# Attention with a layer norm and a feed-forward branch: ScalarE's program written out, the ring of three score banks counted over the whole run

**Trace summary.** How to read it: one execution, slowest core, us unless ns; L and a number is a source line. 1 busy time by engine, 2 the same in 40 slices (tenths; PEclk the granted TensorE clock), 3 DMA queues, 4 the chain that set the end, 5 groups by cost and what they waited for, 6 DMA issues and landing times.

```text
span 1735.1 us, 44670 instructions
## 1 busy us (share of the span) xinstructions
PE 1692.8 (98%) x15044; PEld 928.3 (54%) x15044; DVE 1519.9 (88%) x2770; ACT 1377.8 (79%) x2683; POOL 202.0 (12%) x346
## 2 busy tenths in 40 slices
PE   5999999989999999999999999999999999999998
PEld 5899888867444444444444444444444444444443
DVE  7655666566899999999999999999999999999991
ACT  5655665554688888888888888888888889888887
POOL 2111011100011010111101011101011110111011
PEclk9999999999899999999999999999999999999999
DMA  4344434443211111212112121112121111212110
GB/s 153 109 129 145 130 117 130 136 136 98 67 51 58 45 57 52 64 51 57 57 45 63 56 60 46 57 45 62 56 61 46 57 57 49 67 51 58 45 36 14
DMA packets 79073, 124.54 MB, mean 72 GB/s; under 512 B 11488, under 2 KB 47712, under 8 KB 78944
## 3 DMA queue, kind: packets, MB, share of 16 engines
q1 hardware_dynamic: 76640, 114.21, 22.4%
q0 software_dynamic: 2304, 8.39, 1.6%
HBM read 70.65 MB, written 50.86 MB: 70 GB/s over the span
## 4 chain that ended last, share of the span: by engine, by line
PE 74%; ACT 1%; issue 0%; POOL 0%; ACTq 0%; DVE 0%
PE ps_out L1070 31%; PE ps_scores L1050 22%; PE ps_maxima L177 17%; PE ps_maxima L1085 2%; PE ps_maxima L1078 1%; ACT probs L936 1%; POOL out L923 0%; POOL Y L919 0%; POOL o_norm L907 0%; ACT o_t L957 0%; ACTq L100 0%; ACT turned L950 0%; DVE rec L1001 0%
## 5 line engine op out<-in xcount | busy, mean ns | idle before, releaser
L987 DVE TENSOR_REDUCE max_halves<-ps_maxima 128x1 f32<-128x512 f32 x2008 | 1224.5, 680 | 15.9 <-PE ps_maxima L177 9.1
L936 ACT ACTIVATE probs<-ps_scores 128x512 f32<-128x512 f32 x2048 | 1078.5, 599 | 146.0 <-PE ps_scores L1050 140.5
L1050 PE MATMUL ps_scores<-q_stack,k_stack 50*128 50x512 f32 x2048 | 729.3, 443 | 9.4 <-ACT probs L936 8.2
L177 PE MATMUL ps_maxima<-k_stack,q_stack 48*128 48x512 f32 x2008 | 676.7, 442 | 0.0
L1070 PE MATMUL ps_out<-probs,v_tile 128*17 128x344 f32 (+3 forms) x8192 | 593.6, 385 | 0.0
L1050 PEld LDWEIGHTS ps_scores<-q_stack,k_stack 50*128 50x128 f32 x2048 | 331.1, 185 | 267.9 <-ACT probs L936 195.5
L177 PEld LDWEIGHTS ps_maxima<-k_stack,q_stack 48*128 48x128 f32 x2008 | 317.2, 186 | 145.4 <-DVE max_halves L987 139.8
L1070 PEld LDWEIGHTS ps_out<-probs,v_tile 128*17 128x17 f32 x8192 | 163.4, 96 | 267.8 <-issue 228.3
L414 ACT ACTIVATE hf<-psA,b1c 128x512 f32<-128x512 f32 x128 | 88.6, 692 | 143.3 <-PE psA L640 142.3
L899 POOL CAST max_hi<-max_neg 16x128 fp32r<-16x128 f32 x63 | 17.6, 280 | 908.2 <-ACT max_neg L943 908.2
L562 DVE TENSOR_TENSOR hl<-hf,hh 128x512 fp32r<-128x512 f32 x128 | 84.1, 686 | 14.2 <-ACT hh L415 13.9
(11 more groups left out here) (84 smaller groups left out, 1009.8 us busy)
## 6 DMA issues: line engine op xcount, KB each, us to landing
qk_parts<-qk_st SPq DMA_DIRECT2D x128, 256.0 KB
q_stack<-qk_parts SPq DMA_DIRECT2D x128, 128.0 KB
k_stack<-qk_parts SPq DMA_DIRECT2D x128, 128.0 KB
v_pairs<-v_st SPq DMA_DIRECT2D x16, 544.0 KB, 6.8
v_tile<-v_pairs SPq DMA_DIRECT2D x64, 136.0 KB
xin<-x SPq DMA_DIRECT2D x16, 512.0 KB, 6.9
q_stack<-qk_parts SPq DMA_DIRECT2D x128, 64.0 KB
k_stack<-qk_parts SPq DMA_DIRECT2D x128, 64.0 KB
```

What stands on the lines that cost most here:

```text
L177: return nc.tensor.matmul(bank, q_stack[rows, qt * P:(qt + 1) * P], k_stack[rows, kh * BANK:(kh + 1) * BANK], start=True, stop=True)
L936: nc.scalar.activation(pr[:, t % NP, s, :], sc[:, score_bank(j, 4 * t + s), :], ACT.Exp, scale=1.0 / D ** 0.5).then_inc(probs_ready, 1)
L987: nc.vector.tensor_reduce(mpart[:, j % 2, s:s + 1], mx[:, max_bank(j, n), :], AX_X, ALU.max).then_inc(maxima_taken, 1)
L1050: nc.tensor.matmul(sc[:, score_bank(j, s), :], ks[r][rows, kt * P:(kt + 1) * P], qs[r][rows, qh * BANK:(qh + 1) * BANK], start=True, stop= ...
```

**Old kernel.**

| what | value |
| --- | --- |
| time, median of 3 runs (lowest to highest) | 1735.05 us (1734.02 to 1738.03) |
| the profiled execution: its own time / its span | 1736.85 us / 1735.1 us |
| TensorE (PE) busy over the span | 1692.8 us, 98%, 15044 matmuls |
| VectorE (DVE) | 1519.9 us, 88%, 2770 instructions |
| ScalarE (ACT) | 1377.8 us, 79%, 2683 instructions |
| in 458 to 1700 us (1242 us): TensorE / VectorE / ScalarE busy | 1233.72 / 1219.60 / 1103.57 us |
| granted TensorE clock, mean over the span | 0.991 of full speed |
| score matmuls (L1050) | x2048, 443 ns mean |
| exponentials (L936) | x2048, 599 ns mean |
| row maxima (L987) | x2008, 680 ns mean |

**Computes.**

```python
def reference(L0_attn_x, L0_attn_Wq, L0_attn_Wk, L0_attn_Wv, L0_ffn_W1, L0_ffn_b1, L0_ffn_W2, L0_ffn_b2):
    # x is (8, 1024, 256) float32; 16 heads of 16 columns
    xn = _layernorm(x, axis=-1)
    q, k, v = ((xn @ W.T).reshape(B, S, H, Hd) for W in (Wq, Wk, Wv))
    energy = jnp.einsum('bqhd,bkhd->bhqk', q, k)
    attn = jax.nn.softmax(energy / jnp.sqrt(jnp.float32(D)), axis=-1)     # D = 256
    attended = jnp.einsum('bhqk,bkhd->bqhd', attn, v).reshape(B, S, D)
    h = jax.nn.relu(jnp.einsum('bsd,fd->bsf', xn, ternary(W1)) + b1)
    ffn = jnp.einsum('bsf,df->bsd', h, ternary(W2)) + b2
    return x + attended + ffn
```

**Patch.** The score bank of a slot is its number over the whole run modulo three, where it was its number within four pairs modulo three, counted from slot 26. TensorE's wait before a score matmul is for the exponential three slots back at every slot. Since 128 is no multiple of three, the banks differ from turn to turn; ScalarE's program, a loop with register-valued semaphore waits, is written out for all 16 turns with constant waits.

```diff
-SCORE_START = 26
...
-        def ring(j, s, start):
-
-            k = (j * SLOTS + s - start) % (UN * SLOTS)
-            return k % NS, NS if k >= NS else k + UN * SLOTS - ((UN * SLOTS - 1 - k) // NS * NS + k)
-
-        def score_bank(j, s):
-            return ring(j, s, SCORE_START)[0]
+        def score_bank(it, j, s):
+
+            return ((UN * it + j) * SLOTS + s) % NS
...
-                    nc.scalar.activation(pr[:, t % NP, s, :], sc[:, score_bank(j, 4 * t + s), :], ACT.Exp,
+                    nc.scalar.activation(pr[:, t % NP, s, :], sc[:, score_bank(it, j, 4 * t + s), :], ACT.Exp,
                                          scale=1.0 / D ** 0.5).then_inc(probs_ready, 1)
...
-            looped(act, NIT, {UN, UN * SLOTS, UN * VB, 32 * UN}, body)
+            for it in range(NIT):
+                body(it, it == 0, it == NIT - 1)
...
-                waitp(pe, probs_ready, it, j, SLOTS, s + 1 - ring(j, s, SCORE_START)[1])
-                nc.tensor.matmul(sc[:, score_bank(j, s), :], ks[r][rows, kt * P:(kt + 1) * P],
+                waitp(pe, probs_ready, it, j, SLOTS, s + 1 - NS)
+                nc.tensor.matmul(sc[:, score_bank(it, j, s), :], ks[r][rows, kt * P:(kt + 1) * P],
```

**Forecast.** VectorE was taken to bound the attention part. Sixteen restarts at 0.56 us give 9.0 us, put at 8.7 as the first may count less: 1735.05 - 8.7 = 1726.4 us, 8 in 10 between 1723.5 and 1730.5 us.

**Outcome.** New time over old: 0.9939, so faster.

The kernel after takes 1725.53 us (median of 5 runs, 1722.39 to 1728.2) against 1735.71 us (median of 5, 1734.02 to 1738.03) before: a ratio of 0.9939 with a 95% interval of 0.9929 to 0.9949, so 8.9 to 12.3 us less. The profiled execution took 1723.96 us, its span is 1722.2 us.

The account below looks back on a forecast made before the run.

Parts of the forecast that it names:

- The cause: Attention, slot 26 and the next, once per four pairs: exponential awaited two slots back, not three; TensorE's 16 waits make 8.2 us.
- VectorE sets the pace: Attention part: VectorE takes row maxima without a gap between restarts and so limits; its waits for maxima make 8.6 us.
- The cost per restart: A pair with the restart takes 20.46 us against 19.90, 0.56 us more; 16 give 9.0 us, 8.7 expected.
- Nothing is caught up: Attention part: VectorE has no idle time elsewhere, so nothing of the 0.56 us per restart is made good later.
- Which slot: In the first pair of each four, slot 26 and the slot after it wait for the exponential two slots back.
- Constants in place of registers bring nothing: ScalarE's semaphore values become constants instead of register values; as ScalarE waits for scores anyway, this brings nothing.
- The way to the other side: Fetching ScalarE's straight program delays an exponential 1.3 us per four pairs: about 1741.5 us; chance of over 0.2% slower 0.03.

**Why the prediction was right.**

**The cause.** What the change removes is one wait on too short a distance per four head pairs. The three score banks were handed out by a count that started again every 128 slots, so at slot 26 TensorE had to wait for the exponential two slots back instead of three, and stood still for up to 0.52 us, 16 times, 8.2 us in all. VectorE, which otherwise takes row maxima without a gap, then got its next chunk late. That this wait is the main cause is shown: put back alone into the kernel after, at the same two slots of every fourth pair, it gave 1734.78 us, where the kernel after takes 1725.53 us and the kernel before, timed beside this run, 1735.02 us. In every pair it gave 1759.0 us. The written-out program of ScalarE alone, with the short distance kept, left the time at 1735.49 us.

**VectorE sets the pace: right.** The forecast was that VectorE limits the attention part, because it takes its maxima without a gap between two restarts, so that whatever delays it is lost. With four of 32 maxima per pair cut to half width the kernel fell to 1694.05 us. It is a near thing, though: once a pair was 0.52 us shorter, VectorE waited for TensorE in every pair, and TensorE was busy for 1201.96 of 1202 us.

**The cost per restart: nearly right.** The forecast took the cost as the 0.56 us by which a pair with the restart is longer, from one reciprocal of VectorE (one per pair) to the next, and not as the 0.41 us of VectorE's idle time, and multiplied by 16. Over the 15 restarts between the first and the last reciprocal the two traces differ by 8.20 us, 0.55 each. The kernel's time fell by 10.2 us (8.9 to 12.3), where 8.7 us had been forecast. The predicted 1726.4 us is 0.9 us off the measured 1725.53 us. The interval's lower end is just above the forecast gain. That what goes beyond the 8.20 us and the 0.44 us of the first restart belongs to the change isn't shown: 2.84 us of the difference of the two traces lie ahead of attention, in code that both kernels share.

**Nothing is caught up: right.** The forecast was that no delay is made good later. With the short wait in every pair, a pair was 0.49 us longer than in the kernel after and the kernel 33.5 us slower; with it in every fourth pair, one cost 0.47 us and the three pairs behind it kept their 19.9 us.

**Which slot: only half right.** The forecast spoke of two slots that wait too early, 26 and the one after it. A distance of two at slot 27 of all 64 pairs cost nothing (1726.77 us). So it is at slot 26 that TensorE arrives before the exponential has ended.

**Constants in place of registers bring nothing: off by about a microsecond.** ScalarE's waits took their values from registers before and are constants after; the forecast gave this nothing, as ScalarE waits for scores anyway. That holds in all slots but the one at which TensorE waits for ScalarE. With the program written out and the restart kept, the pair with the restart took 20.39 us instead of 20.46 us. So of the 0.56 us some 0.49 are the short distance and 0.07 the looped program; the pairs with the short wait put back into the kernel after, whose program is written out, took 20.39 us too. The forecast had the right sum for the change because it counted all 0.56 us as the short distance: the piece that it put at nothing was inside the pair that it measured. To that extent, about a microsecond, the number came out by luck. In the whole kernel that piece can't be seen: 1735.49 us against 1735.02 us.

**The way to the other side: the fetch of a written-out program.** The forecast's way to a slower kernel was that ScalarE's written-out program pauses while its code is fetched; it priced this at 1.3 us per turn, a price for which no row stood, and held it unlikely. None appeared: between the ramp and the last few pairs every pair of the kernel after takes 19.9 us. A pause of this kind does exist, but on the other form. When ScalarE's program was kept a loop, with three turns in each pass so that the ring could still run through, each of its three jumps back cost 2.9 to 4.0 us, and the kernel took 1735.37 us, the whole gain lost.

**What to carry to other kernels.**

A ring of buffers whose length doesn't divide the loop's has one short distance per pass. Its price is found by comparing the period of the pacing engine with and without it, which counts more than that engine's idle gap, and only at a slot where the producer arrives early does it cost at all. To get rid of it here, writing the program out was better than lengthening the loop; before choosing the longer loop, see in a trace whether it jumps back without a pause. When an experiment moves the time by nothing, look into its trace before believing it: here a gain of 9 us and a new loss of 10 us stood in the same run.

**What the runs showed of the hardware.**

**ScalarE's long loop pauses at its jump back, its straight program and its short loop don't.** With ScalarE's loop of one turn (kernel before) and with its program written out, no pair is longer than 19.91 us but for the restarts. The loop of three turns has, at the first jump back, 1.69 us without any work before the first exponential of the next pass, in an idle time of 1.88 us. The pages' rows on the instruction queue that grew with ScalarE's program (packets, MB, share of 16 engines) are, for the kernel before, the kernel after and the loop of three turns:

```profile
q14 instruction: 22, 0.18, 0.0%
```

```profile
q14 instruction: 39, 0.32, 0.1%
```

```profile
q14 instruction: 57, 0.47, 0.1%
```

The loop of three turns moved more packets than the straight program, which runs every instruction once. Within 620 to 1660 us this queue moved 2 packets in the kernel before, 21 in the kernel after and 36 with the loop of three turns. So the long loop's code was brought in again pass by pass, and the short loop's was not. The Trainium skill (Advanced Engine Details and Errata, ISA Cache) gives a cache of 32 KB in two lines of 256 instructions each for the engines other than TensorE. In the traces a turn of ScalarE's program has 184 instructions when it is written out and 324 when it is the body of a loop, 128 exponentials and 12 copies among them: the kernel after executes 44670 - 42709 = 1961 instructions less than before for the 14 turns that had been looped, 140 a turn. By that page, as an estimate, the 324 of one turn fit into the 512 of the two lines, and the 974 of three turns don't. The traces agree with that order; no run here shows the size itself.

**The clock falls after a stall of TensorE's supplier.** In the loop of three turns TensorE had waited 0.70 us for the late exponential before the granted clock of the next 5 us averaged 0.66; at the second jump TensorE had waited 0.66 us, and it was 0.52 over 7 us. With that, pauses of 1.88 and 1.84 us of ScalarE became losses of 2.9 and 4.0 us. The stops of 0.4 to 0.5 us at slot 26 left the clock at 1.00 (1017 to 1027 us of the kernel before).

**The clock's share of the time varies from one execution to the next.** Of 25 timed runs of the kernel before, the two fastest (1731.15 and 1731.28 us) had a mean granted clock of 0.995 over the span, the three slowest (1737.53 to 1738.42 us) 0.990. Where in the run this arises was seen only in the profiled execution of each kernel, and at the start of attention these differ. The mean granted clock of 436 to 470 us was 0.75 before and 0.85 after (same columns; the first line is before):

```profile
436.00:470.00 34.00, 32.43 (x225) 14.69 (x223) 30.45 (x52) 20.89 (x41) 2.58 (x4) 0.75 0.24 65
```

```profile
436.00:470.00 34.00, 32.80 (x261) 14.95 (x258) 32.77 (x56) 25.18 (x50) 1.72 (x4) 0.85 0.28 76
```

It was 0.70 in the run with the short wait at slot 27, whose first reciprocal came 44.75 us after VectorE cleared its bank, against 42.90 us before and 41.06 us after. The loop of three turns, with 0.70 too, took 44.76 us for it, and the kernel before with ScalarE's program written out, with 0.75, 42.87 us. So the ramp was longer where the clock of this window was lower, by up to 3.7 us among the three kernels here that don't stop at slot 26. The 1.84 us by which the ramps before and after differ are probably of that kind but for the first restart. No kernel was profiled twice, so this isn't shown to be the execution's doing alone. In the five timed runs of after, too, the two slowest (spans of 1726.4 and 1725.2 us) are those with a mean clock of 0.991, the others having 0.993 or 0.994. The two levels are 1.2 and 2.4 GHz. The Trainium skill (TensorE: Matmul & The Clock Gate, "What's actually happening") says that the number of matmuls run at the lower one at a kernel's start changes between runs of the same kernel. The traces are in line with that for a stretch in the middle, with 0.70 to 0.90 in that window over the eight profiled kernels, of which each was profiled once.
